# Graph attention of a fused GNN and FFN kernel: the rounds of three blocks, written out in place of a loop on four engines

**Profile.** One profiled execution on the slowest core, in us unless ns is written; L12 is line 12 of the kernel. 1 busy time (PEld: TensorE's weight loads), 2 busy tenths in 40 slices (PEclk: granted clock), 3 DMA queues, 4 the chain that ended last, 5 costly groups with the idle time before them and its releaser, 6 DMA issues. The chain is left out here.

```text
span 6337.8 us, 104789 instructions
## 1 busy us (share of the span) xinstructions
PE 4515.4 (71%) x23232; PEld 3431.3 (54%) x23437; DVE 3970.4 (63%) x7274; ACT 2035.9 (32%) x4728; POOL 2842.5 (45%) x2898
## 2 busy tenths in 40 slices
PE   0688888888778888888859779355555553439990
PEld 0556666666565666666649779343344342416660
DVE  4677777777667777777766656795444445713332
ACT  0134454545324555555533323320000000314440
POOL 0066666666107777777400010007777774061116
PEclk9999999999989999999979889687767776559995
DMA  6466556556236666666420030013333332122113
GB/s 88 141 185 181 173 171 176 173 174 174 81 129 200 187 182 183 180 184 183 127 91 0 0 103 0 10 36 103 104 103 103 104 104 68 42 96 71 61 55 121
DMA packets 352764, 736.54 MB, mean 116 GB/s; under 512 B 75533, under 2 KB 193809, under 8 KB 352477
## 3 DMA queue, kind: packets, MB, share of 16 engines
q0 software_dynamic: 189824, 588.23, 31.8%
q1 hardware_dynamic: 162782, 146.70, 8.1%
HBM read 634.25 MB, written 100.43 MB: 116 GB/s over the span
## 5 line engine op out<-in xcount | busy, mean ns | idle before, releaser
L967 POOL DMA_INDIRECT rows_a<-kv_scratch,att_idx x848 | 872.6, 1029 | 971.2 <-issue 540.9
L728 POOL DMA_INDIRECT rows_a<-k_scratch,sage_sum_idx x832 | 798.0, 959 | 856.2 <-issue 852.0
L967 POOL DMA_INDIRECT rows_c<-kv_scratch,att_idx x816 | 871.5, 1068 | 353.0 <-issue 245.0
L1425 PE MATMUL ps<-rows_a 128*128 128x258 f32 x1664 | 610.9, 532 | 469.9 <-DMA rows_a<-k_scratch,sage_sum_idx 310.9
L1105 PE MATMUL ps<-attention_rows_b,att_work 128*128 x3328 | 870.4, 403 | 77.5 <-DVE att_work L1213 37.4
L1024 ACT ACTIVATE attention_rows_b<-ps x1664 | 649.2, 390 | 598.0 <-PE ps L1119 374.0
L1425 PEld LDWEIGHTS ps<-rows_a 128*128 128x128 f32 x1664 | 419.4, 264 | 661.0 <-DVE sage_rows_b L1403 410.4
L1105 PEld LDWEIGHTS ps<-attention_rows_b,att_work 128*128 128x128 f32 x3328 | 612.3, 196 | 212.3 <-issue 125.2
L1403 DVE TENSOR_TENSOR sage_rows_b<-sage_rows_b,ps 128x258 f32 x832 | 353.0, 424 | 564.3 <-PE ps L1425 370.0
L1119 PE MATMUL ps<-rows_a,att_work 128*128 128x264 f32 x1696 | 516.6, 431 | 82.0 <-DVE rows_a L1227 63.8
L1119 PE MATMUL ps<-rows_c,att_work 128*128 128x264 f32 x1632 | 504.9, 431 | 55.3 <-issue 27.4
(11 more groups left out here) (396 smaller groups left out, 9295.8 us busy)
## 6 DMA issues: line engine op xcount, KB each, us to landing
kv_scratch<-rows_c SPq DMA_DIRECT2D x100, 256.0 KB
rows_a<-kv_scratch,att_idx POOLq DMA_INDIRECT x848, 3.7
slot_in<-rows_c SPq DMA_DIRECT2D x1, 13568.0 KB
rows_a<-slot_in SPq DMA_DIRECT2D x106, 128.0 KB
slot_out<-rows_a POOLq DMA_DIRECT2D x106, 128.0 KB
rows_a<-k_scratch,sage_sum_idx POOLq DMA_INDIRECT x832, 2.7
rows_c<-kv_scratch,att_idx POOLq DMA_INDIRECT x816
h_scratch<-rows_a SPq DMA_DIRECT2D x2, 6400.0 KB
```

The source lines that it names most:

```text
L728: pool.indirect_dma_start(ring[:, slot, 0:D], None, table, bass.IndirectOffsetOnAxis(ap=idx[:, slot:slot + 1], axis=0)).then_inc(landed[sl ...
L967: pool.indirect_dma_start(r.halves[h][:, u, 0:KV], None, c.kv_dram[:, :], bass.IndirectOffsetOnAxis(ap=idx[:, slot:slot + 1], axis=0)).the ...
L1425: mm = pe.matmul(c.ps[:, to:to + nw], s_buf[:, q, u, :], rhs, start=True, stop=True)
```

**Timings so far.**

- median of 3 runs: 6341.12 us (6338.59 to 6346.97)
- profiled execution, its time: 6339.42 us
- its span, first to last instruction: 6337.8 us
- granted TensorE clock, mean over the span: 0.875
- attention of layer 0, with its end: about 357 to 1662 us
- attention of layer 1, with its end: about 1912 to 3160 us

**Reference program.**

```python
def _ga_layer(h, src, dst, Wq, Wk, Wv, Wo, g, b):        # called twice, 8 heads of 32
    q, k, v = (h @ Wq), (h @ Wk), (h @ Wv)                # each reshaped to (n, 8, 32)
    e = jnp.sum(q[dst] * k[src], axis=-1) / np.sqrt(DK)
    m = jax.ops.segment_max(e, dst, num_segments=n)
    a = jnp.exp(e - m[dst])
    z = jax.ops.segment_sum(a, dst, num_segments=n)
    msg = v[src] * (a / (z[dst] + 1e-09))[:, :, None]
    agg = jax.ops.segment_sum(msg, dst, num_segments=n).reshape(n, H * DV)
    return _layer_norm(agg @ Wo + h, g, b)
```

**Patch.**

`rounds` calls `body` for rounds 1 to 16 from a Python loop. The four engines that use it get rounds 1 to 15 as 15 separate pieces of program with constant block numbers, in each of the two layers. Round 0, round 16 and the last block were written out already. POOL's loop at L970 is not touched, nor is any other loop of the program.

```diff
     body(0, ROUND)
-    with eng.Fori(1, ROUNDS - 1) as i:
+    for i in range(1, ROUNDS):
         body(i, ROUND)
-    body(ROUNDS - 1, ROUND)
     body(ROUNDS, BLOCKS - ROUNDS * ROUND)
```

**Outcome.** The edit saved 2.1% of the run time.

The changed kernel takes 6206.84 us, median of 4 runs (6204.34 to 6211.34), against 6343.1 us for the kernel before, also 4 runs (6338.59 to 6346.97). The ratio is 0.9785, with a 95% interval of 0.9771 to 0.980: 2.15% faster. The forecast was 6212. The profiled execution took 6208.77 us.

The account below looks back on a forecast made before the run. The prediction took the once-per-block ring DVE, PE, ACT, PE, DVE as the bound. Steps of 22.9 us (2106.8 replacing 2236.0) gave 129.2 us less, 57.4 of it layer 0's program reading: 6212 us, range 6165 to 6275.

Parts of the forecast that it names:

- Back edges of layer 0, 57.4 us: Layer 0's attention: ACT reads its loop body from memory again each round, about 3.8 us per back edge, 57.4 us.
- 57 us that no engine worked for: The two attentions, 1305 and 1248 us: same instructions, nearly the same busy times, so the difference was taken as waiting.
- what comes late behind it: Layer 0's loop: delay following ACT's 3.0 us branch, together about 3.8 us per back edge.
- Register work, 71.8 us: Loop rounds in both layers: ALU operations for waits on PE and ACT go, 0.6 us a step on each.
- the ring DVE, PE, ACT, PE, DVE closes once in a block and sets the step: Attention blocks: these engines waiting on each other in turn set the time per block; POOL does not.
- Reading of program, nothing: Written-out rounds: program read from memory is already inside the written-out steps' time, so no cost was added.
- Rival 4: Attentions: each program packet stops its engine 2.8 us, 113 packets on PE, 316 us lost, 6526 us; chance 0.05.
- DVE, SP, POOL, nothing: Attention rounds: SP runs ahead of the blocks and POOL keeps its loop, so neither was given any gain.
- The sum: Both layers' marked stretches: 2106.8 us replace 2236.0, 129.2 us less, giving 6210.2 profiled and 6212 in the median.
- near 22.9 us in both layers, equal within 0.3 us: Sign to check: time between starts of the once-per-block matmul in the changed kernel's two attentions.
- The forecast of 1.95 us for DVE's wait at the scan: Sign to check: DVE's wait for PE at L1256, 2.43 us a step in the loop, should be near 1.95 throughout.
- Rival 2: Attentions: only layer 0's program reading goes, middle rounds keep layer 1's step; 57.4 us, 6284 in the median; chance 0.10.

Follow-up runs that it names:

- first shifted kernel: Kernel before, all loops kept, with 64 semaphore increments that nobody waits for ahead of ACT's rounds in layer 0 only: 6338.64 us.
- a dose: Changed kernel with 12 unneeded semaphore increments per block on PE, ahead of turning the scan's ends (layer 0) or third batch's sums (layer 1): 6357.17 us.
- the two small steps moved forward: Changed kernel with PE's turning of the scan's ends and carry's columns put ahead of the same batch's sums: 6203.63 us, ratio 0.9784 to the kernel before.
- the two-fold padding: Kernel before, all loops kept, with 64 semaphore increments that nobody waits for ahead of ACT's rounds in each layer: 6285.07 us, ratio 0.9907.

**Why the prediction was right.**

*Back edges of layer 0, 57.4 us.* Right in size, since the size was the measured difference of the layers, and right in engine. What it consists of was misread: "57 us that no engine worked for" and, beyond the 3.0 us of the branch, "what comes late behind it". In the marked stretches PE worked 26.3 us longer in layer 0, at a granted clock of 0.98 against 1.00, and was idle for 31.1 us more. The lower clock stands in every layer with the stall (layer 0 before, with PE or DVE alone written out, layer 1 of the first shifted kernel) and in no layer without a stall or a dose. The increments add what no row of before showed: the place of ACT's body decides, and moving it 64 instructions moves the stall from one layer to the other. 57 us go in the kernel with 64 increments in each layer, which has every loop and all register work still.

*Register work, 71.8 us (129.2 − 57.4).* Right in kind, and a little small: 22.80 a step and not 22.9 makes 80.8 us. The shares were wrong. I gave PE and ACT 0.6 us each; alone, PE is worth 0.66 and ACT 0.11, and putting PE's back costs 0.80. Counting ALU rows on an engine prices that engine's sequencer, not the path, and on PE the count was short as well: in a loop round of layer 1 its sequencer has 63 ALU and 176 fused register rows, in three steps after none and 144, which is 4.0 us less or 1.3 us a step. About half of that showed in the step, so that the count of 0.6 came near 0.66 was luck.

*What sets the step.* Here a step of my reasoning failed: "the ring DVE, PE, ACT, PE, DVE closes once in a block and sets the step", with DVE's wait as its mark. The wait did fall with the step, but with the two small steps moved forward it vanished and the step stayed. What fits all runs is that PE's stream of instructions in their order bounds the step, matmuls and register work alike, with short waits of its own: a dose of 1.74 us raised the step even at the better place, by 0.49. Whether the array or the sequencer is the fuller part of that stream stays open; no run took the matmuls away.

*Reading of program, nothing.* Right. 44 packets on PE's queue in 850 us (one in 19 us, as forecast from 3 in 56), and the step is shorter. In the whole execution that queue has 98 packets more than before (137 against 39), where 113 were forecast. Rival 4 had priced 2.8 us for each. The stall came with a branch back to a body that is read again in each round, as layer 1 with the shifted body shows, and not with reading as such.

*DVE, SP, POOL, nothing.* DVE's part was not priced by itself; alone it changes nothing (6340.31). PE and ACT without DVE and SP come within 0.07 us a step. POOL's loop costs nothing.

*The sum.* Two small errors cancel, and that they do is luck: the steps gave 9 us more than forecast (2106.8 against 2097.8), and what lies outside them took 7.5 more. The step forecast, "near 22.9 us in both layers, equal within 0.3 us", held. A gap of 3.0 us on ACT still stands in a round (815 to 890 us), but it is a wait for PE's sums, and layer 1 had such waits before (2.68 us behind 2226.19); the gap at a branch is gone with the branch. The forecast of 1.95 us for DVE's wait at the scan was high by 0.2. Rival 2 (only layer 0's reading, 6284) is what the two-fold padding really does, 6285; it was a sound price for a kernel that leaves the register work in.

**What to carry to other kernels.**

Where a program has the same code written out and in a loop, a mark that runs once per block prices the loop before anything is built: the full-work stretch next to the loop gave 22.9 where 22.80 came. Register work for waits on a loop's variable was paid on the engine whose stream is fullest, here PE (0.66 to 0.80 us a step), with 0.11 to 0.15 on ACT and nothing that shows on DVE alone; find that engine by taking it away on one engine at a time, and don't take the longest wait in the list for the bound. ACT's loop, which read its program again in each round, was cured by moving it 64 instructions, and the same edit brought that on in the other layer. Where a stage got longer, compare PE's busy time and granted clock as well as its waits: here the stall cost a second time through the clock.

**What the hardware showed unexpectedly.**

The same 327 instructions of ACT's loop cost 3.8 us more per round or nothing by their place: 24.93 and 23.68 us a step before, 23.67 and 24.87 with the body 64 instructions later in both layers, 23.68 and 23.70 with another 64 ahead of layer 1. A stall of about 3 us on ACT, with PE idle for 2.50 us behind it, was followed by TensorE at a granted clock of 0.50 for a stretch of that round, and 26.3 of the 57.4 us by which layer 0 was longer are PE's longer busy time. A semaphore increment on PE shows 51 ns of its own and holds the stream for about 0.14 us.
